# First cross-attention: the context norm's scale and shift moved into the key weights and the rotated keys, the first pair by column halves

## What was changed

The context norm's scale goes into the key weights (ScalarE scales them while it makes the leading part of the first half of the columns, and scales the others in place), so that ScalarE's copy of a turned round is already the leading part and VectorE only subtracts. The norm's shift, through the key weights, becomes one number for each key column: TensorE makes these with the weights as the standing operand and the shift as a single moving column (`shifts`), and they are added in the products with sines and cosines. The latents' scale and shift are applied when their turned form is copied. The first pair's rotation is done by column halves, with half of its DMAs issued by ScalarE. GpSimd makes the weights' rests for pairs 4 to 7 between its later splits. Two of the `keep_clock` calls are gone, and half of the third pair's keys stands ahead of the turn of the queries. The order of the first loads changes.

```diff
...
+def norm_plain(v, chain, n, src, dst):
+    v.wait_ge(n.std_ready, n.nth)
+    chain(v.reciprocal(n.rstd, n.std))
+    v.tensor_scalar(dst, src, n.mean, n.rstd, ALU.subtract, ALU.mult).then_inc(n.normed, 1)
...
-    sp.dma_start(k.x[:, :], i.x).then_inc(k.x_loaded, 16)
-    for part, done in enumerate((c.early_loaded, k.stream.loaded["a"])):
+
+    def key_weights(part, done):
         cols = slice(part * HALF, part * HALF + HALF)
         sp.dma_start(k.stream.at("wk0", KD)[:, :, cols], i.wk0.rearrange("p (k n) -> p k n", k=KD)[:, :, cols]).then_inc(done, 16)
+
+    key_weights(0, c.early_loaded)
+    sp.dma_start(k.x[:, :], i.x).then_inc(k.x_loaded, 16)
+    sp.dma_start(c.sin, i.sin).then_inc(c.angles_loaded, 16)
+    key_weights(1, k.stream.loaded["a"])
+    sp.dma_start(c.cos, i.cos).then_inc(c.angles_loaded, 16)
     k.stream.next += 1
+    k.stream.load(sp, 2)
     sp.dma_start(k.rows0[:, :, :], i.rows0).then_inc(k.rows0_loaded, 16)
-    sp.dma_start(c.cos, i.cos).then_inc(c.angles_loaded, 16)
-    sp.dma_start(c.sin, i.sin).then_inc(c.angles_loaded, 16)
-    k.stream.load(sp, 2)
...
+    for half in range(2):
+        sp.wait_ge(c.sined, half + 1)
+        cross0_swap(sp, k, 0, range(2), slice(half * HALF, half * HALF + HALF))
     for j in range(PAIRS):
...
+def keys0_shift(k, part):
+    return (k.psE, k.psB)[part][:, 0:PAIRS // 2]
...
-    engine.tensor_tensor(c.wkl[:, :, cols], k.stream.at("wk0", KD)[:, :, cols], c.wkh[:, :, cols].bitcast(F32),
-                         ALU.subtract).then_inc(c.wk_lo, 1)
+    for d in range(KD):
+        last = engine.scalar_tensor_tensor(out=c.wkl[:, d, cols], in0=k.stream.at("wk0", KD)[:, d, cols],
+                                           scalar=k.table("g0")[:, d:d + 1], in1=c.wkh[:, d, cols].bitcast(F32), op0=ALU.mult,
+                                           op1=ALU.subtract)
+    last.then_inc(c.wk_lo, 1)
...
+def cross0_scaled_weights_lo(pool, k, u):
+    c, cols = k.c0, slice(2 * u * P, 2 * (u + 1) * P)
...
     pool.wait_ge(c.turned_lo, CTX0_ROUNDS)
-    for u in range(1, PAIRS // 2):
-        pool.wait_ge(c.wk_hi, 1 + u // 2)
-        cross0_weights_lo(pool, k, u)
+    pool.wait_ge(c.wk_hi, 2)
+    cross0_scaled_weights_lo(pool, k, 1)
+    pool.wait_ge(c.roped, 1)
+    pool.wait_ge(c.wk_hi, 4)
     for u in range(KT):
+        if u % 4 == 2:
+            cross0_scaled_weights_lo(pool, k, 2 + u // 4)
...
-        chain(v.tensor_copy(k.hiT[:, :, round_cols(r)], k.gainedT[r % 2]))
-        v.tensor_tensor(k.loT[:, :, round_cols(r)], k.gainedT[r % 2], k.hiT[:, :, round_cols(r)].bitcast(F32),
+        v.tensor_tensor(k.loT[:, :, round_cols(r)], round_bank(k, r), k.hiT[:, :, round_cols(r)].bitcast(F32),
                         ALU.subtract).then_inc(c.turned_lo, 1)
...
     parts_of_round(0)
     normed_rows(1)
+    parts_of_round(1)
     v.wait_ge(k.x_loaded, 16)
     norm_stats(v, chain, q.n, k.x[:, :])
-    parts_of_round(1)
     v.wait_ge(c.wk_hi, 1)
     cross0_weights_lo(v, k, 0)
-    v.wait_ge(k.rows0_loaded, 16)
-    norm_gained(v, chain, q.n, k.x[:, :], k.y[:, :], k.rows0[:, 0, :], k.rows0[:, 1, :])
     parts_of_round(2)
+    norm_plain(v, chain, q.n, k.x[:, :], k.y[:, :])
     parts_of_round(3)
-    norm_copy(v, q.n, k.psD, k.yT[:, :, :])
+
+    def shifted(j, to, of, by):
+        return v.scalar_tensor_tensor(out=to, in0=of, scalar=k.keys_shift[:, j:j + 1], in1=by, op0=ALU.add, op1=ALU.mult)
 
     def multiply(j):
-        v.wait_ge(c.keys, j + 1)
+        if j == PAIRS // 2:
+            v.wait_ge(c.gained, CTX0_ROUNDS + 2)
+        v.wait_ge(c.keys, j + 2)
         need(v, c.scored, j - AHEAD0 + 1)
-        if j == 0:
-            v.wait_ge(c.angles_loaded, 32)
-            v.wait_ge(c.signed, 1)
...
-                    last = v.tensor_tensor(to[:, part], keys0_half(k, j, half), by[:, part], ALU.mult)
+                    last = shifted(j, to[:, part], keys0_half(k, j, half), by[:, part])
             else:
-                last = v.tensor_tensor(to, k.psA[:, :], by, ALU.mult)
+                last = shifted(j, to, k.psA[:, :], by)
             last.then_inc(done, 1)
...
+    def multiply_first():
+        v.wait_ge(c.gained, CTX0_ROUNDS + 1)
+        for half in range(2):
+            part = slice(half * HALF, half * HALF + HALF)
+            v.wait_ge(c.keys, half + 1)
+            v.wait_ge(c.signed, half + 1)
+            last = shifted(0, c.ks[0][:, part], keys0_half(k, 0, half), c.sin[:, part])
+            last.then_inc(c.sined, 1)
+            last = shifted(0, c.kc[0][:, part], keys0_half(k, 0, half), c.cos[:, part])
+        last.then_inc(c.multiplied, 1)
+
+    def rope_first():
+        v.wait_ge(c.multiplied, 1)
+        for half in range(2):
+            part = slice(half * HALF, half * HALF + HALF)
+            v.wait_ge((c.early_loaded, c.swapped[0])[half], 16 + 64)
...
-    multiply(0)
+    v.wait_ge(c.angles_loaded, 32)
+    multiply_first()
     multiply(1)
+    rope_first()
     query_blocks(v, k, q)
-    rope(0)
     multiply(2)
...
-    chain(v.tensor_tensor(k.x[:, :], k.x[:, :], k.rows0[:, 2, :], ALU.add))
+    v.wait_ge(k.rows0_loaded, 16)
+    chain(v.tensor_tensor(k.x[:, :], k.x[:, :], k.rows0[:, 0, :], ALU.add))
...
-        a.activation(c.wkh[:, :, cols], k.stream.at("wk0", KD)[:, :, cols], ACT.Copy).then_inc(c.wk_hi, 1)
+        for d in range(KD) if part == 0 else ():
+            last = a.activation(c.wkh[:, d, cols], k.stream.at("wk0", KD)[:, d, cols], ACT.Copy, scale=k.table("g0")[:, d:d + 1])
+        if part == 1:
+            a.wait_ge(c.wk_hi, 3)
+            last = a.activation(c.wkh[:, :, cols], k.stream.at("wk0", KD)[:, :, cols], ACT.Copy)
+        last.then_inc(c.wk_hi, 1)
...
+    def weights_in_place(done, cols):
+        a.wait_ge(c.wk_hi, done)
+        for d in range(KD):
+            w = k.stream.at("wk0", KD)[:, d, cols]
+            last = a.activation(w, w, ACT.Copy, scale=k.table("g0")[:, d:d + 1])
+        last.then_inc(c.wk_hi, 1)
 
     def gain(r):
         a.wait_ge(c.turned, r + 1)
-        need(a, c.turned_lo, r - 1)
-        for d in range(KD):
-            last = a.activation(k.gainedT[r % 2][:, d, :], round_bank(k, r)[:, d, :], ACT.Identity, scale=k.table("g0")[:, d:d + 1],
-                                bias=k.table("b0")[:, d:d + 1])
-        last.then_inc(c.gained, 1)
+        a.activation(k.hiT[:, :, round_cols(r)], round_bank(k, r), ACT.Copy).then_inc(c.gained, 1)
+
+    def shift_copy(part):
+        a.wait_ge(c.turned, CTX0_ROUNDS + 1 + part)
+        pairs = slice(part * PAIRS // 2, (part + 1) * PAIRS // 2)
+        a.activation(k.keys_shift[:, pairs], keys0_shift(k, part), ACT.Copy).then_inc(c.gained, 1)
...
     deviations(0)
-    a.wait_ge(k.tables_loaded, 16)
     gain(0)
     deviations(1)
     gain(1)
+    a.wait_ge(k.tables_loaded, 16)
+    weights_hi(0)
     norm_root(a, q.n, 1.0 + EPS, EPS * EPS)
-    weights_hi(0)
     gain(2)
     gain(3)
+    shift_copy(0)
+
+    a.wait_ge(c.angles_loaded, 32)
+    for half in range(2):
+        for quad in (1, 3):
+            rows, cols = slice(32 * quad, 32 * quad + 32), slice(half * HALF, half * HALF + HALF)
+            last = a.activation(c.sin[rows, cols], c.sin[rows, cols], ACT.Copy, scale=-1.0)
+        last.then_inc(c.signed, 1)
+    a.wait_ge(q.n.turned, q.n.nth_turned)
+    for d in range(KD):
+        last = a.activation(k.yT[:, d, :], k.psD[:, d * N:(d + 1) * N], ACT.Identity, scale=k.table("gl0")[:, d:d + 1],
+                            bias=k.table("bl0")[:, d:d + 1])
...
+    for half in range(2):
+        a.wait_ge(c.sined, half + 1)
+        cross0_swap(a, k, 0, range(2, 4), slice(half * HALF, half * HALF + HALF))
+        if half == 0:
+            weights_in_place(1, slice(HALF // 2, HALF))
+    shift_copy(1)
+    weights_in_place(2, slice(HALF, 2 * HALF))
     weights_hi(1)
-
-    a.wait_ge(c.angles_loaded, 32)
-    for quad in (1, 3):
-        rows = slice(32 * quad, 32 * quad + 32)
-        last = a.activation(c.sin[rows, :], c.sin[rows, :], ACT.Copy, scale=-1.0)
...
-        if r == CTX0_ROUNDS - 1:
-            keep_clock(pe, k, k.psE, 6)
+
+    def shifts(part):
+        k.stream.wait(pe, "wk0") if part else pe.wait_ge(c.early_loaded, 16)
+        for j in range(PAIRS // 2):
+            at = (part * PAIRS // 2 + j) * P
+            for d in range(KD):
+                last = pe.matmul(keys0_shift(k, part)[:, j:j + 1], k.stream.at("wk0", KD)[:, d, at:at + P],
+                                 k.table("b0")[:, d:d + 1], start=(d == 0), stop=(d == KD - 1))
+        last.then_inc(c.turned, 1)
+
+    pe.wait_ge(k.tables_loaded, 16)
+    shifts(0)
...
-            pe.wait_ge(c.gained, 3 + halves.start)
+            pe.wait_ge(c.turned_lo, 3 + halves.start)
...
-        if halves.stop == 2:
+        if j == 0 or halves.stop == 2:
...
     norm_turn(pe, k, q.n, k.y, k.psD)
+    shifts(1)
     keys(0, range(1, 2))
     keys(1, range(1, 2))
+    pe.wait_ge(c.gained, CTX0_ROUNDS + 1)
```

(73 more changed lines are left out.)

## The program it belongs to

```python
xn  = layer_norm(x, ln_lat_g, ln_lat_b)          # 64 x 256
cn  = layer_norm(ctx, ln_ctx_g, ln_ctx_b)        # 1024 x 256
q   = xn @ Wq                                    # 64 x 1024
k   = cn @ Wkv[:, :1024]                         # 1024 x 1024
v   = cn @ Wkv[:, 1024:]
k   = k * cos + rotate_half(k) * sin             # the angles by key position
x   = x + softmax(clip(q k^T / 8)) v @ Wo + bo   # per head
```

## The kernel as it stood

| what | us |
|---|---|
| time, median of 3 (lowest to highest) | 264.86 (264.74 to 265.01) |
| time of the profiled execution | 263.9 |
| span in its trace, slowest core (all cores) | 262.1 (259.1 to 262.1) |
| busy PE / DVE / ACT / POOL | 238.9 / 159.3 / 123.1 / 67.2 |
| first product of the first pair's keys starts | 18.34 |
| last product of the third pair's keys ends | 30.36 |

### One profiled run, no edit

The page is one execution under the profiler, slowest core; times in us unless marked ns, Lnnn a source line. Parts: engine busy times, 40 slices in busy tenths (PEclk is TensorE's granted clock), DMA queues, the critical chain, the costliest instruction groups (busy, mean ns, idle before and its releaser), DMA issues.

```text
span 262.1 us, 6317 instructions; the slowest of 8 cores (259.1 to 262.1 us)
## 1 busy us (share of the span) xinstructions
PE 238.9 (91%) x2671; PEld 182.0 (69%) x2671; DVE 159.3 (61%) x314; ACT 123.1 (47%) x205; POOL 67.2 (26%) x56
## 2 busy tenths in 40 slices
PE   0499989999998999899999998979989999999994
PEld 0495868988997654565664686969779877765552
DVE  0897899978772139775113568888886045364232
ACT  1163533546696578546141425644747342472210
POOL 1005727758433210000085000708270000000000
PEclk9999999999999999999999999999999999999999
DMA  5994789996606499422808940000089999970000
GB/s 78 320 327 159 178 238 273 266 258 216 203 3 220 168 274 348 174 54 110 316 6 244 315 198 3 3 3 3 1 250 307 322 361 328 350 295 0 3 0 10
DMA packets 9772, 47.05 MB, mean 180 GB/s; under 512 B 1552, under 2 KB 1936, under 8 KB 6800
## 3 DMA queue, kind: packets, MB, share of 16 engines
q1 hardware_dynamic: 9744, 46.65, 56.6%
HBM read 42.39 MB, written 0.07 MB: 162 GB/s over the span
## 4 chain that ended last, share of the span: by engine, by line
PE 64%; DVE 19%; ACT 7%; issue 6%; DMA 2%; DVEq 0%; ACTq 0%
PE psA L1107 5%; PE psE L92 3%; PE psE L1678 3%; PE psF L74 3%; ACT workspace L260 3%; DVE workspace L1215 3%; PE psF L75 2%; PE psF L76 2%; DMA raw<-in_ctx 2%; PE psE L83 2%; PE psB L74 2%; PE psA L74 2%; PE psB L107 2%; PE psE L114 2%; PE psA L75 2%
## 5 line engine op out<-in xcount | busy, mean ns | idle before, releaser
L273 POOL TENSOR_TENSOR pl<-workspace,ph 128x1152 fp32r<-128x1152 f32 x6 | 16.0, 2680 | 37.0 <-ACT ph L267 37.0
L74 PE MATMUL psF<-ctx_hi,ph 128*128 128x258 f32 x68 | 20.5, 301 | 0.9 <-DVE pl L273 0.9
L75 PE MATMUL psF<-ctx_lo,ph 128*128 128x258 f32 x68 | 19.2, 283 | 0.0
L76 PE MATMUL psF<-ctx_hi,pl 128*128 128x258 f32 x68 | 19.2, 283 | 0.0
L260 ACT ACTIVATE turned<-turned 128x1024 f32<-128x1024 f32 x8 | 8.5, 1061 | 13.4 <-DVE turned L511 13.4
L1215 DVE TENSOR_REDUCE workspace<-workspace 128x128 f32<-128x1152 f32 x6 | 13.3, 2229 | 1.7 <-ACT workspace L1276 1.3
L74 PEld LDWEIGHTS psF<-ctx_hi,ph 128*128 128x128 f32 x68 | 12.8, 189 | 1.5 <-DVE pl L273 1.1
L1039 POOL TENSOR_TENSOR slot_b<-slot_b,workspace 128x2048 f32<-128x2048 f32 x1 | 4.6, 4561 | 36.0 <-DMA slot_b<-in_f_w 36.0
L500 DVE TENSOR_TENSOR workspace<-psA,workspace 128x1024 f32<-128x1024 f32 x10 | 11.9, 1219 | 3.0 <-PE psA L76 3.0
L75 PEld LDWEIGHTS psF<-ctx_lo,ph 128*128 128x128 f32 x68 | 12.9, 190 | 0.0
L76 PEld LDWEIGHTS psF<-ctx_hi,pl 128*128 128x128 f32 x68 | 12.9, 189 | 0.0
(11 more groups left out here) (464 smaller groups left out, 676.9 us busy)
## 6 DMA issues: line engine op xcount, KB each, us to landing
workspace<-workspace SPq DMA_DIRECT2D x32, 128.0 KB, 2.9
turned_e<-in_e SPq DMA_DIRECT2D x3, 768.0 KB, 9.0
probs_e<-in_e SPq DMA_DIRECT2D x3, 768.0 KB, 16.3
rows_e<-in_e SPq DMA_DIRECT2D x3, 768.0 KB, 21.6
slot_b<-in_f_w SPq DMA_DIRECT2D x2, 1024.0 KB, 7.5
probs_h<-in_f_h SPq DMA_DIRECT2D x2, 1024.0 KB, 8.6
rows_h<-in_f_h SPq DMA_DIRECT2D x2, 1024.0 KB, 14.6
weights_e<-in_e SPq DMA_DIRECT2D x2, 768.0 KB, 13.0
```

The lines of the kernel that those rows point to most:

```text
L74: pe.matmul(out, lh, rh, start=start, stop=False)
L75: pe.matmul(out, lh, rl, start=False, stop=False)
L76: return pe.matmul(out, ll, rh, start=False, stop=stop)
L273: engine.tensor_tensor(w.pl[e % 2][:, 0:w.tiles, :], pr, w.ph[e % 2][:, 0:w.tiles, :].bitcast(F32), ALU.subtract).then_inc(w.rested, 1)
```

## A guess before measuring

TensorE was taken to set the pace up to the third pair's keys, then VectorE. Shift passes 3.5 us, less 2.2 of clock keeping and 0.2 of relief, gave 1.1 us later: 265.9 us, 8 times in 10 between 264.2 and 267.0.

## Measured

Run time went up by 0.83%.

| | before | after |
|---|---|---|
| median of 20 runs, us | 264.89 | 267.89 |
| ratio (95% interval) | 1 | 1.0083 (1.0062 to 1.0105) |
| the profiled execution: time / span, us | 263.9 / 262.1 | 264.97 / 263.2 |
| busy PE / DVE / ACT / POOL, us | 238.9 / 159.3 / 123.1 / 67.2 | 241.6 / 160.3 / 124.8 / 64.9 |

The change makes the kernel 0.83% slower, 2.2 us, about 267.1 us for 264.9.

The account below looks back on a forecast made before the run.

Parts of the forecast that it names:

- TensorE's own order decides: Up to the third pair's keys at 30.36 us the chain of waits runs on TensorE, which waited little for VectorE or ScalarE.
- two passes of shift products cost more than the clock-keeping products that they replace: On TensorE before the third pair's keys: shift products add 3.5 us, removed clock-keeping products save 2.2 us.
- About 0.2 us of the relief of VectorE and ScalarE is on the path: Lighter splits save only about 0.2 us, at TensorE's first product at 21.44 us, which took 0.43 us.
- A pass costs 1.75 us, by its weights and not its columns: Each shift pass on TensorE, eight products with full 128x128 weights and one moving column, costs 1.75 us, set by weights.
- The first pass adds 0.4 us over the six clock-keeping products: On TensorE, a shift pass of 1.75 us comes in and clock-keeping products of 1.34 us go.
- Taking away the three clock-keeping products between query projection and query turn gives 0.86 us: On TensorE, removing these clock-keeping products takes their full 0.86 us off the path.
- VectorE's chain "keeps its length or grows a little": From the third to the sixth pair's keys (43.69 us): three-operand rotation products and moved GpSimd splits add little; none summed.
- A falling clock was set outside the range: TensorE's clock falling during the nearly empty shift products would take the time beyond the range of 264.2 to 267.0 us.

## Afterwards

### Why the prediction was wrong

The forecast was a slower kernel by 1.1 us, 265.9 us, on the argument that TensorE's own order decides and that two passes of shift products cost more than the clock-keeping products that they replace. Measured were 2.2 us. The direction was right, and so was the price of a pass; the size was half, and 267.1 us lies just over the upper end of the range, 267.0. Of the other terms three made the kernel some 1.7 us slower than the sum had it and two some 0.6 us faster, so part of the error cancelled.

**The main cause of the slowdown is the second shift pass,** eight products with full 128x128 weights and one moving column each, put between the two halves of the first pairs' keys, where TensorE of the kernel before had nothing to wait for on five of eight cores. It took 1.8 us of TensorE on the path and set off falls of TensorE's clock. With that pass alone left out the changed kernel took 0.9998 of before's time (0.9976 to 1.0021); with both passes alone put into the kernel before (the first in place of six clock-keeping products) it took 1.0094 (1.0062 to 1.0126), as much as the whole change.

Step by step:

- *About 0.2 us of the relief of VectorE and ScalarE is on the path.* Too low, and booked in the wrong place. The product of 0.43 us that it was read from had no wait: with the lighter splits and the second pass left out, the stage from the first keys to their second halves took 3.21 us, against 3.23 on that core before. But the slowest core wasn't typical. On three of before's eight cores TensorE stood 0.9 to 1.3 us in that stage, because VectorE had waited as long for a DMA with the latents' scale and shift; the changed kernel doesn't need those rows there, and none of its cores waits. That is a mean of 0.4 us a core.
- *A pass costs 1.75 us, by its weights and not its columns.* Right: 1.8 us from the start of the second pass to the next product, and the same with 128 moving columns. The Trainium skill, "TensorE: Matmul & The Clock Gate", section "LDWEIGHTS (loading the stationary operand)", puts a weight load at about P / 1.2 ns with P the weights' columns, which is 107 ns for 128; the trace agrees, with 0.11 us a record for 1, 64 or 128 columns.
- *The first pass adds 0.4 us over the six clock-keeping products.* Right only where TensorE hadn't waited. On two such cores of before it was 1.7 us from the last turn of the context to the first keys (1.98 on a third), and with the pass it is 2.14 on seven of eight cores. The other five cores of before took 2.4 to 2.8, as they waited 0.45 to 0.67 us for VectorE's rest of the key weights, which the pass and the lighter splits now cover. The mean went from 2.30 to 2.26 us: nothing, on average. One core of the changed kernel took 3.08, as its key weights landed only at 13.7 us.
- *Taking away the three clock-keeping products between query projection and query turn gives 0.86 us.* This step failed. The stage took 5.96 us before and 5.92 after. The products had stood in a wait for ScalarE, which scales the queries; the change put the scaling of the key weights in place and their leading parts ahead of that (on one core ScalarE was at them until 27.7 us, while the projection had been done at 26.2), so that on cores whose clock held TensorE waited 0.4 to 0.5 us where the products had been, although half of the third pair's keys had been moved in front. With the queries scaled first the stage fell to 5.32 us and the kernel to 1.0049 (1.0025 to 1.0073) of before.
- *VectorE's chain "keeps its length or grows a little".* Under-sized, at nought in the sum: from the first scores to the sixth pair's keys it grew by 0.6 us (13.39 to 13.99, medians of the eight cores). With two-operand products in place of the three-operand ones it was 13.63, so about 0.4 is the third operand (1.28 us against 1.22 for 1,024 columns, 0.74 against 0.68 for 512), and the rest came while GpSimd's splits, put later, ran beside an addition of VectorE.
- *A falling clock was set outside the range.* It fell in ordinary runs. 42 of 104 cores had a lowered mean clock, against 5 of 232 before; on the profiled cores key products of 0.23 us took 0.43 for 3.5 us. Where it fell, the stage from the second halves to the query projection took 4.3 to 4.5 us for 2.94, and 0.5 to 0.7 of that came back, as the wait for ScalarE behind it shrank. In all runs the cores without a fall had a mean span of 261.1 us before and 263.1 after, those with a fall 264.2 after: the greater part of the loss is there without any fall. With 128 moving columns in the same products there were falls on 5 of 96 cores, and the time was 1.0059 (1.0028 to 1.0089) of before, about 0.6 us less than the changed kernel's, in intervals that overlap.

The sum with measured terms, as means of the eight profiled cores: 1.8 for the second pass, 0 for the first, -0.4 for the wait for the DMA that is gone, 0.3 for the falls less what came back, 0 for the clock keeping taken away, 0.5 for VectorE's chain. That is 2.2 us, what these cores lost by the start of the sixth pair's keys. The terms are differences of single profiles, good to some 0.2 us. They also say why the kernel with the pass left out is level with before, although the wait for ScalarE and VectorE's longer chain are still in it: 0.65 us (mean) of VectorE's chain and 0.2 around the queries, against the 0.4 of the wait that is gone and 0.1 ahead of the first keys. What is left is a mean core 0.3 us longer, which the interval up to 1.0021 allows.

### What to carry to other kernels

A product with full weights and one moving column isn't small: it costs TensorE what its weights cost, and should stand where TensorE waits anyway, or the number should be made elsewhere. Before a filler's time is booked as a gain, look at what the engine would have waited for in its place, in the changed order of the other engines. And on eight cores compare stages on every core from a common event: the slowest core's span mixed a late DMA (2.4 us) into a difference of 2.2, and that core's rows didn't show a wait that three others had.

### What the runs showed of the hardware

- TensorE's clock can fall while TensorE has no gap. On core 1 of the changed kernel it was busy throughout the stretches from 20 to 25.1 us and was granted 0.50 of its clock from 21.7 us on, starting 0.4 us after a pass of one-column products had ended. It isn't every core's fate: three of eight in the profiled execution, 42 of 104 in all runs counted.
- The same eight 128x128 products, in 16 records, took 1.8 us with 1 and with 128 moving columns; the falls were on 42 of 104 cores with 1 and on 5 of 96 with 128.
- VectorE's addition of 128x1024 numbers in SBUF took 1.22 us alone, 1.57 with GpSimd's splits beside its first 0.5 us, and 1.39 to 1.81 on three cores of other kernels with them beside all of it. One of GpSimd's splits of the key weights, 1.28 us otherwise, took 2.28 beside VectorE's products in the same kernel.
- One execution's cores began their first turns within 7.2 to 10.1 us of the span's start in the kernel before, and within 7.5 to 10.9 us with the second pass left out, all eight running the same program. On the latest of these, at 10.9 us, VectorE got its first context rows at 7.64 us, on the seven others between 4.1 and 5.6.
